# Layer 1's attention in one stage: messages of one block of edges beside scores of a later one

## The edit

- `score_phase`, `softmax_phase` and `message_phase` go, and one `blend_phase` takes their place. Its unit is a slot of one block: in slot t every engine works on the messages of block t and on the scores of block t+6 (`LEAD`).
- Keys and (values minus keys) stand in one table row of 256 + 264 floats, so that a block is gathered once. The edge term is made once; the identity matmul adds the gathered keys to it in PSUM. VectorE multiplies the sum by the queries, and adds the same sum to (values minus keys), which gives values plus edge term.
- The attributes of two pairs of steps lie on partitions 0 to 63 and 64 to 127, with the edge weights held twice. The targets of the edges come to all partitions by a broadcast transfer in place of a matmul. ScalarE copies the spread queries out of PSUM.
- The maximum of a chunk is kept as in layers 2 and 3, and its chain of scans and transposes is dealt over the last two slots of each chunk. There is one message bank pair in PSUM.
- The sums go into the accumulator and are divided and added to x in the dense stage of layer 2. The flags of the borders go through DRAM, and the graph stage no longer makes the flags of the softmax stage. Layers 2 and 3 load the flags by chunk.

```diff
-                dve.wait_ge(dset, 16 * H)
-                c.up(dve.tensor_tensor(g["startf"][:], dn[:, 1:CE + 1], dn[:, 0:CE], ALU.not_equal))
-                dve.tensor_tensor(g["endf"][:], dn[:, 1:CE + 1], dn[:, 2:CE + 2], ALU.not_equal).then_inc(windowed, 1)
...
+                if settle:
+                    t = Tally(dve, settled)
+                    t.then(dve.tensor_scalar(inv[:], acc[:, :, 0:MW].rearrange("p n (h c) -> p n h c", h=H)[:, :, :, C], 1e-16, None, ALU.add))
+                    t.then(dve.reciprocal(inv[:], inv[:]))
...
+                        m = acc[:, bass.ds(n, 1), 0:MW].rearrange("p a (h c) -> p (a h) c", h=H)[:, :, 0:C]
+                        dve.tensor_tensor(m, m, inv[:, bass.ds(n, 1), :].rearrange("p a h -> p (a h)").unsqueeze(2).to_broadcast([P, H, C]), ALU.mult).then_inc(settled, 1)
+                        dve.wait_ge(settled, n * 2 + 3)
+                        dve.tensor_tensor(x.rearrange("p (h c) -> p h c", h=H), x.rearrange("p (h c) -> p h c", h=H), m, ALU.add).then_inc(settled, 1)
+                        dve.wait_ge(settled, n * 2 + 4)
+                    dve.bn_stats(st[:, bass.ds(n, 1), :].rearrange("p a s -> p (a s)"), x).then_inc(dv, 1)
...
+                            parts = lambda k: stage[:, u, k * D:(k + 1) * D].rearrange("p (h c) -> p h c", h=H)
+                            dve.tensor_tensor(moved[:, u, :].rearrange("p (h c) -> p h c", h=H)[:, :, 0:C], parts(2), parts(1), ALU.subtract).then_inc(lined, 1)
...
-def score_phase(nc, con, g, alpha, by_src, queries, places_of, attr_t, we, we3, edge3):
...
+def blend_phase(nc, con, g, acc, queries, table, targets, attr_t, we, we3, edge_parts, borders):
...
+    B = RUN // G
+    LEAD = B + B // 2
+    SCALE = 1.0 / math.sqrt(C)
+    WIDE = D + MW
...
+        rows = sb("rows", [ROWS, 2, RUN, WIDE])
+        places = sb("places", [P, 2, RUN * P], BF16)
+        attr = sb("attr", [128, B, PAIR * P])
...
+                def body(c, h):
+                    chain = not ends_at(c, CHUNKS - 1)
+                    for b in range(B):
+                        here, ahead, hence = (block_at(c, h, b + k) for k in (LEAD, LEAD + 1, 1))
+                        if here:
+                            ask(*here, 0)
+                        if b == 0 and not known(c, 0):
+                            act.wait_ge(gapped, c + 1)
+                            act.activation(weight[:], gap[:], ACT.Exp, scale=SCALE).then_inc(weighed, 1)
+                        if ahead:
+                            turn(*ahead)
+                        if here:
+                            ask(*here, 1)
+                        if b == B - 1 and chain:
+                            act.wait_ge(fading, c + 2)
+                            act.activation(fade[:, 1], fade[:, 0], ACT.Exp, scale=SCALE).then_inc(faded, 1)
+                        if hence:
+                            spot(*hence)
                 act.wait_ge(setup, 2)
...
+                def ask(c, h, b, v, word):
+                    n = c * B + b
+                    t = node_tiles(nc, word, b)[v]
+                    if v == 0:
+                        pe.wait_ge(hot_ts, n + 1)
+                    if v or b or not known(c, 1):
+                        pe.wait_ge(copied, n * GP + v)
+                    q = queries[:, bass.ds(t, 1), :].rearrange("p a d -> p (a d)")
+                    for w in range(PAIR):
+                        mm = pe.matmul(ps_q[0:P, w * D:(w + 1) * D], hot_t[:, b % 2, v * PAIR + w, :], q, start=True, stop=True)
+                    mm.then_inc(askset, 1)
+                def keys(c, h, b):
+                    n = c * B + b
+                    pe.wait_ge(attrset[b], c * 16 * GP + 16 * GP)
+                    pe.wait_ge(gathered[h * B + b], (c - h) * 8 * G + 16 * G)
+                    if b >= 2 or not known(c, 1):
+                        pe.wait_ge(used, n - 1)
+                    to = lambda u: ps_k[b % 2][0:P, u * D:(u + 1) * D]
+                    for w in range(PAIR):
+                        for v in range(GP):
+                            half = slice(v * ED, (v + 1) * ED)
+                            pe.matmul(to(v * PAIR + w), attr[half, b, w * P:(w + 1) * P], we[half], start=True, stop=False)
+                        for v in range(GP):
+                            u = v * PAIR + w
+                            mm = pe.matmul(to(u), ident[0:P, 0:P], rows[0:P, h, b * G + u, 0:D], start=False, stop=True)
+                    mm.then_inc(keyed, 1)
+                def part(c, h, b):
+                    n = c * B + b
+                    if b or not known(c, 1):
+                        pe.wait_ge(lifted, n)
+                    for w in range(PAIR):
+                        for v in range(GP):
+                            half = slice(v * ED, (v + 1) * ED)
+                            at = v * 512 + MW + w * H
+                            mm = pe.matmul(ps_o[0:P, at:at + H], attr[half, b, w * P:(w + 1) * P], we3[half], start=True, stop=True)
+                    mm.then_inc(parted, 1)
+                def total(c, h, b):
+                    n = c * B + b
+                    pe.wait_ge(hotset, n + 1)
+                    pe.wait_ge(mset, n + 1)
                     for u in range(G):
...
+                        at = u // PAIR * 512
+                        mm = pe.matmul(ps_o[0:P, at:at + MW], hot[:, h, b * G + u, :], rows[0:P, h, b * G + u, D:WIDE],
+                                       start=u % PAIR == 0, stop=u % PAIR == PAIR - 1)
+                    mm.then_inc(summed, 1)
+                def body(c, h):
+                    chain = not ends_at(c, CHUNKS - 1)
+                    words = [None if ends_at(c + k, CHUNKS) else load_stairs(pe, g, c + k) for k in (1, 2)]
                     for b in range(B):
...
+                        here = block_at(c, h, b + LEAD)
+                        word = words[(b + LEAD) // B - 1]
+                        if here:
+                            ask(*here, 0, word)
+                            keys(*here)
+                        if b == B - 2 and chain:
+                            pe.wait_ge(scored, (c + 2) * B)
+                            pe.transpose(peak_t, score[:, 1 - h].rearrange("p s h -> p (s h)"), ident[0:P, 0:P]).then_inc(turned, 1)
+                        if here:
+                            ask(*here, 1, word)
+                        if b == B - 1 and chain:
+                            pe.wait_ge(begun, c + 2)
+                            pe.matmul(starts[:, 0:1], begins[:, 0].rearrange("a s h -> a (s h)"), unit[:], start=True, stop=True)
+                            pe.matmul(starts[:, 1:2], begins[:, 1].rearrange("a s h -> a (s h)"), unit[:], start=True, stop=True).then_inc(colled, 1)
+                        if not known(c, 0) and (b or not known(c, 1)):
+                            pe.wait_ge(added, (c * B + b) * GP)
+                        if here:
+                            part(*here)
+                        if not known(c, 0):
+                            total(c, h, b)
+                        if b == B - 2 and chain:
+                            pe.wait_ge(scanned, c + 2)
+                            pe.transpose(ends_row[:, 0:128], head[:, P - 1:P], ident[:])
+                            pe.transpose(ends_row[:, 128:256], tail[:, 0:1], ident[:]).then_inc(rowed, 1)
+                        if b == B - 1 and chain:
+                            pe.wait_ge(hotset, (c + 1) * B + 1)
+                            pe.wait_ge(peaked, c + 2)
+                            pe.matmul(factor, hot[0:1, 1 - h, 0, :], fade[:, 2], start=True, stop=True)
+                            pe.transpose(most_e, most[:], ident[:]).then_inc(returned, 1)
...
+                def offer(c, h, b):
+                    n = c * B + b
+                    dve.wait_ge(keyed, n + 1)
+                    dve.wait_ge(copied, (n + 1) * GP)
+                    mine = rows[0:P, h, b * G:(b + 1) * G]
+                    k = ps_k[b % 2][0:P, :]
+                    dve.tensor_tensor(mine[:, :, 0:D], k.rearrange("p (u d) -> p u d", u=G), asked[:, b % 2], ALU.mult).then_inc(multiplied, 1)
+                    v = mine[:, :, D:].rearrange("p u (h c) -> p u h c", h=H)[:, :, :, 0:C]
+                    dve.tensor_tensor(v, v, k.rearrange("p (u h c) -> p u h c", u=G, h=H), ALU.add).then_inc(used, 1)
+                def judge(c, h, b):
+                    n = c * B + b
+                    dve.wait_ge(multiplied, n + 1)
+                    products = rows[0:P, h, b * G:(b + 1) * G, 0:D].rearrange("p u (h c) -> p u h c", h=H)
+                    dve.tensor_reduce(score[:, h, b * G:(b + 1) * G, :], products, AX.X, ALU.add).then_inc(scored, 1)
...
+                def message(c, h, b):
+                    n = c * B + b
+                    dve.wait_ge(used, n + 1)
+                    v = rows[0:P, h, b * G:(b + 1) * G, D:].rearrange("p u (h c) -> p u h c", h=H)
```

(107 more changed lines are left out.)

679 lines of the change are left out of this document (230 added, 449 removed).

## The program it belongs to

```python
q = (x @ Wq.T + bq).reshape(n, HEADS, OUT_CH)
k = (x @ Wk.T + bk).reshape(n, HEADS, OUT_CH)
v = (x @ Wv.T + bv).reshape(n, HEADS, OUT_CH)
e = (edge_attr @ We.T).reshape(-1, HEADS, OUT_CH)
k_e = k[src] + e
v_e = v[src] + e
alpha = jnp.einsum('ehc,ehc->eh', q[dst], k_e) / jnp.sqrt(jnp.float32(OUT_CH))
m = jax.ops.segment_max(alpha, dst, num_segments=n)
m = jnp.where(jnp.isfinite(m), m, 0.0)
p = jnp.exp(alpha - m[dst])
s = jax.ops.segment_sum(p, dst, num_segments=n)
w = p / (s[dst] + 1e-16)
out = jax.ops.segment_sum(v_e * w[:, :, None], dst, num_segments=n)
out = out.reshape(n, HC) + (x @ Wskip.T + bskip)
```

## Baseline

| | us |
|---|---|
| median of three runs | 5146.89 |
| lowest, highest | 5133.85, 5156.12 |
| the profiled execution's own time | 5128.81 |
| its span in the trace | 5127.0 |
| TensorE (matmul) busy | 3300.3 (64%) |
| VectorE busy | 2418.1 (47%) |
| GpSimd busy | 2203.0 (43%) |
| ScalarE busy | 1493.5 (29%) |
| mean granted TensorE clock | 0.71 of full |

### One profiled run, no edit

How to read it: one execution, slowest core, us unless ns; L and a number is a source line. 1 busy time by engine, 2 the same in 40 slices (tenths; PEclk the granted TensorE clock), 3 DMA queues, 4 the chain that set the end, 5 groups by cost and what they waited for, 6 DMA issues and landing times. The chain is left out here.

```text
span 5127.0 us, 60629 instructions
## 1 busy us (share of the span) xinstructions
PE 3300.3 (64%) x13676; PEld 2472.6 (48%) x13677; DVE 2418.1 (47%) x4980; ACT 1493.5 (29%) x3348; POOL 2203.0 (43%) x2426
## 2 busy tenths in 40 slices
PE   0222279981799999916778765766776157767662
PEld 0221169971367777614545543544554135555451
DVE  4100056666445555574555553444544734444447
ACT  0000034430112221102333324444444144444442
POOL 2777710000055555505666643455544034555450
PEclk7555589995877777756787876666666566666665
DMA  2000000002133333303333322222222122222220
GB/s 83 2 1 1 1 1 2 2 1 50 56 96 96 95 97 94 90 14 87 103 104 105 102 75 76 71 74 74 75 70 70 27 79 72 73 79 75 72 74 28
DMA packets 213405, 313.65 MB, mean 61 GB/s; under 512 B 101898, under 2 KB 155111, under 8 KB 212964
## 3 DMA queue, kind: packets, MB, share of 16 engines
q0 software_dynamic: 99072, 243.36, 17.4%
q1 hardware_dynamic: 114275, 69.65, 5.3%
HBM read 288.69 MB, written 26.03 MB: 61 GB/s over the span
## 5 line engine op out<-in xcount | busy, mean ns | idle before, releaser
L1248 POOL DMA_INDIRECT t_rows<-table_h,t_istage x896 | 850.3, 949 | 825.2 <-PE t_pso L1348 488.0
L1348 PE MATMUL t_pso<-t_rows,t_hot 125*125 125x272 f32 (+1 forms) x1792 | 661.2, 530 | 7.0 <-DVE t_rows L1462 3.5
L1013 POOL DMA_INDIRECT s_rows<-table_k,s_istage x448 | 424.1, 947 | 305.3 <-DVE alpha L1152 174.5
L1013 POOL DMA_INDIRECT a_msg<-table_v,a_istage x448 | 455.0, 1016 | 220.7 <-issue 129.6
L1348 PEld LDWEIGHTS t_pso<-t_rows,t_hot 125*125 125x125 f32 x1792 | 443.7, 260 | 115.9 <-issue 10.2
L370 POOL DMA_INDIRECT rotation_list<-r_pstage,r_istage x400 | 393.6, 984 | 140.3 <-issue 138.3
L1727 PE MATMUL a_pso<-a_msg,a_hot 125*125 125x256 f32 x896 | 296.2, 487 | 169.4 <-DVE x L1685 142.9
L1393 DVE TENSOR_TENSOR acc<-acc,t_pso 125x272 f32 (+1 forms) x448 | 192.9, 431 | 378.8 <-PE t_pso L1348 160.2
L1116 PE MATMUL s_psq<-acc,s_hot 125*125 x896 | 368.6, 583 | 0.0
L509 ACT COPY r_neu<-r_psn 128x384 f32<-128x384 f32 (+2 forms) x448 | 184.3, 418 | 615.0 <-remote 389.6
L532 PE MATMUL r_psn<-r_neu 128*128 128x128 f32 x768 | 163.6, 297 | 307.4 <-issue 182.8
(11 more groups left out here) (400 smaller groups left out, 5869.9 us busy)
## 6 DMA issues: line engine op xcount, KB each, us to landing
t_rows<-table_h,t_istage POOLq DMA_INDIRECT x896
s_attr<-in_attr_t SPq DMA_DIRECT2D x224, 62.5 KB
a_attr<-in_attr_t SPq DMA_DIRECT2D x224, 62.5 KB
s_rows<-table_k,s_istage POOLq DMA_INDIRECT x448
a_msg<-table_v,a_istage POOLq DMA_INDIRECT x448
table_h<-d_stage SPq DMA_DIRECT2D x50, 132.8 KB
rotation_list<-r_pstage,r_istage POOLq DMA_INDIRECT x400
rotation_list<-l_pad SPq DMA_DIRECT2D x1, 4806.0 KB
```

The costliest lines, as they stand in the source:

```text
L1013: pool.indirect_dma_start(out=rows[:, b, u, 0:D], out_offset=None, in_=table, in_offset=bass.IndirectOffsetOnAxis(ap=istage[:, h, at:at + ...
L1248: pool.indirect_dma_start(out=rows[:, h, s, :], out_offset=None, in_=table, in_offset=bass.IndirectOffsetOnAxis(ap=istage[:, h, s:s + 1], ...
L1348: mm = pe.matmul(ps_o[b % 2][0:P, at:at + mw], hot[:, h, b * G + u, :], rows[0:P, h, b * G + u, 0:mw], start=u % PAIR == 0, stop=u % PAIR ...
```

## Measured

The kernel now needs 11.6% less time.

The changed kernel takes 4540.06 us (median of 10 runs, 4532.64 to 4557.37), the kernel before 5140.66 us (10 runs) beside it: ratio 0.8838, 95% interval 0.8816 to 0.8859. It is faster by 11.6%, about 600 us. The forecast was 5020 us, with a range of 4890 to 5150.

A forecast was written before the change was run, and what follows sets the result against it. TensorE was taken to bound the new stage: 112 slots of 13.4 us (1500) plus 15 replace 1628 us, saving 113; with -29 and +30 elsewhere, 5147 became about 5030, shaded to 5020 us, range 4890 to 5150.

The forecast's parts named there:

- the price of a slot: Layer 1's new single stage: each block costs 12.6 us of TensorE work plus 0.8, so 13.4 us; 112 slots take 1500 us.
- filling and draining: Start and end of layer 1's new stage: about 15 us on top of the 1500 us of slots.
- may let edge products overlap: New stage: two halves of the partitions might save another 1 us per slot; forecast shaded from 5030 to 5020 us.
- The premise that TensorE's work, at its measured price, set the old score stage: Old score stage: TensorE sets the pace, with no idle time before the query matmuls; VectorE idles 319.2 of 700 us.
- The strongest way to slower: New stage: lower TensorE clock and unhidden handovers make slots 15 us, kernel near 5215 us; slower overall had chance 0.13.
- VectorE stays hidden: New stage: VectorE needs some 7 us per slot with the scans' share, so it hides behind TensorE's 13.4 us.
- the graph stage: Outside layer 1's attention: seven VectorE passes over 3,500 elements leave this stage, -29 us.
- all the additions: Outside the new stage: dividing and adding in layer 2's dense stage, and the extra subtraction, cost about +30 us.

## Looking back

### Why the prediction was wrong

**The direction and the place were right.** One stage in place of three makes the kernel faster, and nearly all of it comes from there: layer 1's attention went from 1639 to 1047 us, the rest of the kernel moved by less than 30 us on either side.

**The size was off by a factor of five in that stage:** 113 us forecast, 592 measured. The step that failed is the price of a slot, the time in which one block passes through the new stage. It was built as "its sum per block, from busy time divided by blocks": 12.6 us of TensorE work and 0.8 for gaps, 13.4 us. Measured were 8.6 us per slot. The sizes of the terms, predicted and measured: queries 3.3 and 2.1, identity 3.3 and 2.3, message sums 2.7 and 2.0, edge products 2.2 and 1.4, edge parts 1.1 and 0.6; together 12.6 and 8.4. So 4.2 of the 4.8 us per slot lie in the terms themselves. Over 112 slots the 4.8 us are 538 us; filling and draining, put at 15 us, took back 69 of them.

**The main cause of the measured outcome** is that a block passes once, in 8.6 us, where it passed through a score stage at 7.0 us, a message stage at 6.3 us and 138 us of softmax (1.2 us per block), 14.5 us in all. It fits because TensorE's work for a slot costs about 8.4 us in place of 12.6, for two reasons.

**First, the clock.** The busy times behind the prediction were taken at a granted clock of 0.75 and 0.78; the new stage runs at 0.98 to 0.99. For queries, identity and sums that is 2.9 us of the slot, about 320 us over 112 slots by the rows. I had taken the half-clock share as a property of the work. Both levels stood in the trace before: the same query matmul took 379 ns at the least and 631 in the median; in the new stage the median is 379. The share was a property of the mix around it: with four full-size identity matmuls added to each block of the old score stage, its clock rose from 0.75 to about 0.98 and the whole kernel became 0.3% slower, where my price said 7%. With the same work of the old stage merely reordered, so that eight-column matmuls cut the run of query matmuls in two, TensorE stayed at 0.50 through 1131 us while 99% busy, and the kernel took 5461.17 us against 5123.29: the same matmuls, each at its half-clock duration (631 ns for a query instruction in the median and at the least).

**Second, the halves of the array.** The prediction saw that two halves of the partitions "may let edge products overlap" and put it at 1 us per slot, which over 112 slots is 112 us; but it took only 10 us off. Four paired products take 1.13 us where they stand by themselves (in the changed kernel without its identity matmuls), against 1.99 us for four unpaired ones at full clock in the kernel before. The Trainium skill, page "TensorEngine Tiling (Array Packing)", section "Theoretical Speedup", gives up to two times for a dimension of 64 or less; the trace agrees, with 1.8 times. So the 1 us was about right, and leaving it out of the sum was the mistake. With the pairing undone in the changed kernel it took 4779.5 us in place of 4540.06, 239 more, but that run changed two things: products and identities also alternated one by one. Products and identities then take 4.9 us of a slot against 3.3, 180 us in all; about 0.9 of the 1.6 us is the pairing, the rest by estimate the alternation. What is left beside the 180 us goes with a lower clock (0.87 against 0.95), so the causes are not independent and their shares must not be added.

**The premise that TensorE's work, at its measured price, set the old score stage was wrong too.** It rested on TensorE showing no idle time before the query matmuls. But leaving the edge parts out of that stage, 1.1 us per block, changed nothing (ratio 1.0002), and adding four matmuls changed almost nothing (1.0034). A busy engine at a low clock had been filling the time. What holds those blocks at 7.0 us was not isolated: with the parts left out, TensorE waited for VectorE, and VectorE for events that the profile gives to no engine of the core's own, in waits of up to 9.5 us. In the new stage, two other runs: a one-row matmul of 0.42 us added to each slot lengthened the stage by 8 us in place of 47 (the kernel took 4524.8 us), and taking 2.3 us of identity work away gave back 0.3 us of a slot (4468.3 us). But with 1.6 us more of products and identities the slot did grow, by 2.0 us. So in the changed kernel TensorE's work and another limit lie close together, the second near the 8.3 us that the slot kept without identities. GpSimd waits there for the message sums to free its row buffers (218 of 800 us), and the gathered rows are asked for two slots later; with the identities gone, TensorE's waits for gathered rows grew from 14 to 43 us of 800. I read this round as the next limit; no run changes the number of buffers or the lead, so it stays a reading.

**The strongest way to slower** was that TensorE without rests is granted a lower clock. In the changed kernel the opposite came: 92% busy in the slots, at a mean clock of 0.97. That was luck in part, for a busy engine can be held at the lower level: the reordered kernel above was 99% busy at 0.50. The Trainium skill, page "TensorE: Matmul & The Clock Gate", section "What's actually happening", says that activity releases the clock; that kernel's measurement decides against it as a rule for every kind of work. The section "HAM oscillation — how this bites in real kernels" of the same page of the Trainium skill tells of waits for data after which the clock falls; the trace agrees for a wait of another kind: where TensorE, in the old score stage without its edge parts, had run ahead and stood idle for 7.6 us until VectorE followed, the clock fell from 1.00 to 0.50.

**What was right:** VectorE stays hidden (76% busy in the slots); the graph stage gained somewhat less than estimated (the attention starts 19 us earlier, -29 forecast), and the parts after it grew by 29 us (about +30 forecast for all the additions). That last match is loose: in three variants of the changed kernel that run the same code behind the stage it took 2076, 2086 and 2107 us. Filling took 84 us, not 15.

**What stays open:** what exactly lifts the clock. My first theory, a run of thin work pulling it down, fell: the same thin run stands in the old stage with identities, at a clock of 0.98. "An unbroken stretch of work on all rows of the array lifts it" was formed on four kernels; for the two that came after it had the direction of the clock right, with identities added (0.75 to 0.98) and with identities taken away (0.95 to 0.85 over the stage), and the time of the first wrong (5131 us where it gave 5230). As it stands it isn't shown, and one trace speaks against it: in the old stage without edge parts two unbroken query runs of 3.78 us passed at 0.50 and the clock stayed there for 20 us, while in the kernel before a run of 3.58 us ended with the clock at 1.00.

### What to carry to other kernels

Before adding up busy times for a new stage, look at the granted clock where they were measured, and price the matmul at both levels: in this kernel the shortest instances of an instruction (379 ns against a mean of 581) told what it costs at full clock. Put a gain that you expect into the sum at its own price: the 1 us per slot written down for the halves was about right and was counted as a tenth. A stage whose engine shows no idle time may still not be paced by that engine, if its clock is low; leaving a little work out or adding some tells in one run. Products with 64 rows or fewer are worth laying on both halves of the partitions and issuing one behind the other, same shapes in runs: here four cost 1.13 us in place of 1.99.

### What the runs showed of the hardware that was not expected

- TensorE can be 99% busy and stay at the 1.2 GHz level for a whole stage (1131 us at a granted clock of 0.50), in a kernel where eight-column, one-row and 64-row matmuls stood between pieces of 2.07 us of work on all rows. No run shows which trait of that order it was. The original order of the same instructions had a clock of 0.75; with four full-size matmuls more per block it had 0.98.
- Adding four full-size matmuls to each of 112 blocks, 370 us at the price of the stage (3.3 us per block), cost 0.3% of the kernel: they took 1.9 us per block at full clock themselves, and the query matmuls beside them fell from 3.3 to 2.05 us.
- The edge parts, eight columns wide, took 1.08 us per block with all attributes on the lower partitions, and 0.60 or 0.61 us with two steps on each half, whether issued alternately or not.
- Eight matmul instructions of 64 rows and 256 columns (four products) took 1.13 us when they alternated between the two halves of the partitions, and 1.99 us on one half, both at full clock.
